# Another order of experts in the first half, with its biases as a stage of their own and the up weights split early

**Profile.** How to read it: one execution, slowest core, us unless ns; L and a number is a source line. 1 busy time by engine, 2 the same in 40 slices (tenths; PEclk the granted TensorE clock), 3 DMA queues, 4 the chain that set the end, 5 groups by cost and what they waited for, 6 DMA issues and landing times.

```text
span 186.8 us, 3346 instructions
## 1 busy us (share of the span) xinstructions
PE 130.7 (70%) x1188; PEld 108.5 (58%) x1188; DVE 97.4 (52%) x415; ACT 84.1 (45%) x228; POOL 27.3 (15%) x36
## 2 busy tenths in 40 slices
PE   0604993858974019700466499999969999999994
PEld 0403752647763016700344495988958879999983
DVE  0786277973548754477987520474386621311230
ACT  3123333766669861185646850074433622354200
POOL 8240210508000000000212000620420200000000
PEclk9999999555579556755556657899999999999999
DMA  5800692960000000000000000000000000000011
GB/s 173 278 0 0 191 268 52 222 250 4 7 0 0 0 0 4 2 0 0 0 0 2 0 4 0 0 2 0 4 0 0 4 0 0 0 5 0 0 57 55
DMA packets 8351, 7.39 MB, mean 40 GB/s; under 512 B 2016, under 2 KB 6656, under 8 KB 8336
## 3 DMA queue, kind: packets, MB, share of 16 engines
q1 hardware_dynamic: 7872, 6.54, 13.0%
q10 hardware_dynamic: 464, 0.66, 1.0%
HBM read 6.63 MB, written 0.56 MB: 38 GB/s over the span
## 4 chain that ended last, share of the span: by engine, by line
PE 56%; DVE 20%; ACT 16%; issue 3%; DMA 3%; POOL 1%; SPq 0%; DVEq 0%; POOLq 0%
PE bank L1410 17%; PE bank L1247 4%; PE bank L1386 4%; ACT qk L957 4%; PE bank L1387 3%; PE bank L1388 3%; PE bank L1216 3%; DMA xin<-x 3%; PE bank L1228 2%; PE bank L1294 2%; PE bank L1325 2%; PE bank L1279 2%; PE bank L1406 2%; PE bank L1307 2%; ACT L977 1%
## 5 line engine op out<-in xcount | busy, mean ns | idle before, releaser
L1410 PEld LDWEIGHTS bank<-wdn,probT 128*128 128x128 f32 x176 | 23.2, 208 | 1.5 <-issue 1.0
L1386 PE MATMUL bank<-x3hi,whi 128*128 128x512 f32 (+1 forms) x40 | 18.0, 451 | 7.9 <-ACT probT L1007 4.0
L1410 PE MATMUL bank<-wdn,probT 128*128 128x128 f32 x176 | 23.5, 291 | 0.0
L1007 ACT ACTIVATE probT<-bank,col 128x512 f32<-128x512 f32 (+1 forms) x24 | 15.1, 650 | 18.0 <-PE bank L1388 17.9
L1007 ACT ACTIVATE prob<-bank,col 128x512 f32<-128x512 f32 (+1 forms) x16 | 10.0, 634 | 20.6 <-PE bank L1388 20.5
L1387 PE MATMUL bank<-x3hi,wlo 128*128 128x512 f32 (+1 forms) x40 | 16.3, 407 | 0.0
L1388 PE MATMUL bank<-x3lo,whi 128*128 128x512 f32 (+1 forms) x40 | 16.3, 406 | 0.0
L1216 PE MATMUL bank<-cst,xn 128*128 128x128 f32 x16 | 4.1, 424 | 15.9 <-DVE xn L369 9.4
L1386 PEld LDWEIGHTS bank<-x3hi,whi 128*128 128x128 f32 x40 | 8.3, 207 | 10.6 <-issue 5.6
L1410 PE MATMUL bank<-wdn,prob 128*128 128x128 f32 x112 | 14.1, 278 | 0.0
L703 DVE SCALAR_TENSOR_TENSOR xn<-bank,bst,xn 128x128 f32<-128x128 f32 x20 | 5.8, 345 | 14.6 <-PE bank L1410 14.6
(11 more groups left out here) (212 smaller groups left out, 274.3 us busy)
## 6 DMA issues: line engine op xcount, KB each, us to landing
wraw<-w_up SPq DMA_DIRECT2D x5, 256.0 KB, 4.6
wdn<-w_down SPq DMA_DIRECT2D x5, 256.0 KB, 6.7
gain<-gain_dram SPq DMA_DIRECT2D x4, 256.0 KB, 5.1
wf<-w_f SPq DMA_DIRECT2D x1, 514.0 KB, 6.5
xin<-x SPq DMA_DIRECT2D x2, 256.0 KB, 4.0
xres<-x SPq DMA_DIRECT2D x8, 64.0 KB, 4.7
out<-xn SPq DMA_DIRECT2D x4, 128.0 KB, 1.9
prob<-w_ada ACTq DMA_DIRECT2D x1, 384.0 KB, 4.5
```

What stands on the lines that cost most here:

```text
L1007: act(hT[k % 2][:, g, c, live], bk(g, UP_BANKS[g][n])[:, live], ACT.Gelu_apprx_tanh, bias=col[:, K_EB1 + e * FC + c:K_EB1 + e * FC + c + 1 ...
L1386: mm(z, hi[:, c * P:(c + 1) * P], xhi, start=True, stop=False)
L1410: last = mm(d, hT[k % 2][:, g, c, t * P:(t + 1) * P], wdn[e][:, c, :], start=c == 0 and e < E, stop=c == FC - 1)
```

**Starting point.**

- median of 2 runs: 188.83 us (187.35 to 190.31)
- the profiled execution, its time: 189.01 us
- its span in the profile: 186.8 us
- mean granted TensorE clock: 0.816
- TensorE matmul busy: 130.7 us (70%)
- VectorE busy: 97.4 us (52%)
- ScalarE busy: 84.1 us (45%)
- GpSimd busy: 27.3 us (15%)
- TensorE busy from 117 to 140.5 us: 21.65 of 23.50 us
- TensorE busy from 140.5 to 176 us: 35.50 of 35.50 us

**Reference program.**

```python
w_be = ...            # softmax gate per sequence, top 2 of 4, renormalised
mask[1, L_head:L_head + L_wrist] = 0.0
mask[2, :L_head] = 0.0
for e in range(E):    # E = 4, H = 512
    h = gelu(context_c @ ew1[e] + eb1[e])
    y = h @ ew2[e] + eb2[e]
    out = out + w_be[:, e][:, None, None] * mask[e][None, :, None] * y
shared = gelu(context_c @ sw1 + sb1) @ sw2 + sb2
return out + shared   # and x = x + this
```

**Change tried.** In half 0 the shared expert comes first, and its `down` leaves the biases out; half 1 is as before. Half 0's biases become a stage of their own: four matmuls into its bank 3 behind its last expert, and one addition on VectorE. The sync queue loads all five up weights ahead of the small transfers into `xsq`, and GpSimd splits all five ahead of `place_v`. VectorE's `token_rows(0)` moves behind `branch_out(1, 1)`. Half 0's last `down` half moves ahead of `up(1, 4)`, and VectorE's `accumulate(0, 4)` ahead of `accumulate(1, 3)`.

```diff
-        SEQ = [[0, E, 1, 2, 3], [0, 1, 2, 3, E]]
+        SEQ = [[E, 0, 1, 2, 3], [0, 1, 2, 3, E]]
...
-            load_up(0)
+            load_up(SEQ[0][0])
+            sp.wait_ge(s["consts_in"], 16)
+            for e in SEQ[0][1:]:
+                load_up(e)
             sp.wait_ge(ln_vals[0], nth(LN_VALS, "mean"))
...
-            for e in SEQ[0][1:]:
-                load_up(e)
             sp.dma_start(wo[:], w_o).then_inc(s["wmlp_in"], 16)
...
-                    sp.wait_ge(s["moe_acc"][g], E + 1 + (i if SEQ[g][E] == E else 0))
+                    sp.wait_ge(s["moe_acc"][g], E + 2 if g == 0 else E + 1 + i)
...
-                        last = nc_v.tensor_tensor(h, y[:, a:a + GT // 2], h, ALU.add)
+                        if k:
+                            last = nc_v.tensor_tensor(h, y[:, a:a + GT // 2], h, ALU.add)
+                        else:
+                            last = nc_v.tensor_copy(h, y[:, a:a + GT // 2])
...
+            def biases(g):
+
+                v.wait_ge(s["moe_acc"][g], E + 1)
+                v.wait_ge(s["moe_y"][g], 2 * E + 3)
+                h = x3[:, T(g), :].rearrange("p t d -> p (t d)")
+                nc_v.tensor_tensor(h, bk(g, 3)[:, :], h, ALU.add).then_inc(s["moe_acc"][g], 1)
...
             modulation(1)
-            token_rows(0)
             hidden_clamp(1)
             feed_forward(1)
             branch_out(1, 1, "ff_ready", R_BF2, x1)
+            token_rows(0)
             accumulate(0, 1)
...
             accumulate(1, 2)
+            accumulate(0, 4)
             accumulate(1, 3)
-            accumulate(0, 4)
+            biases(0)
             accumulate(1, 4)
...
             start()
+            split_up(4)
             split_up(0)
-            split_up(4)
+            split_up(1)
+            split_up(2)
+            split_up(3)
             place_v(0)
             place_v(1)
-            split_up(1)
             root_squares(1, 0)
             gate_exp(0)
             root_y(1)
-            split_up(2)
             root_hidden(1)
             root_squares(1, 1)
-            split_up(3)
             gate_exp(1)
...
                     pe.wait_ge(s["identr_ready"], 1)
+                    if g:
+                        pe.wait_ge(s["wtT_ready"][g], 1)
...
                     if e == E:
-                        mm(d, wtT[:, g, t * P:(t + 1) * P], sel[0:E + 1, S_B2:S_B2 + D], start=True, stop=False)
-                        mm(d, x3hi[:, g, t * P:(t + 1) * P], identr[:], start=False, stop=False)
+                        if g:
+                            mm(d, wtT[:, g, t * P:(t + 1) * P], sel[0:E + 1, S_B2:S_B2 + D], start=True, stop=False)
+                        mm(d, x3hi[:, g, t * P:(t + 1) * P], identr[:], start=g == 0, stop=False)
...
+            def biases(g):
+
+                pe.wait_ge(s["wtT_ready"][g], 1)
+                pe.wait_ge(s["moe_acc"][g], E + 1)
+                for t in range(TG):
+                    last = mm(bk(g, 3)[:, t * D:(t + 1) * D], wtT[:, g, t * P:(t + 1) * P], sel[0:E + 1, S_B2:S_B2 + D],
+                              start=True, stop=True)
+                last.then_inc(s["moe_y"][g], 1)
...
             up(1, 3, 3, 4)
+            down(0, 4, 2, 4)
             up(1, 4, 0, 1)
             up(1, 4, 1, 2)
             down(1, 3, 0, 2)
             down(1, 3, 2, 4)
+            biases(0)
             up(1, 4, 2, 3)
             up(1, 4, 3, 4)
-            down(0, 4, 2, 4)
             down(1, 4, 0, 2)
             down(1, 4, 2, 4)
```

**Effect.** The edit cost 6.0% of the run time.

The kernel became slower: 198.65 us in the median (196.84 to 199.71, 11 runs) against 190.11 us (186.56 to 192.82, 10 runs) for the kernel before. The ratio is 1.060, 95% interval 1.053 to 1.067; it leaves out executions of either kernel that lie more than 1.5% above its fastest, so it is above the ratio of the medians, 1.045. The profiled execution took 196.84 us, the shortest of them; its span (from the first instruction to the last) is 194.7 us.

The account below looks back on a forecast made before the run. One serial chain until about 141 us, then TensorE without a gap to 184.1 us, so lengthening either is paid. Terms 2.3 + 1.1 + 1.9 = +5.3 us at most, taken as +4.4: 193.2 us, range 190 to 196.5.

Parts of the forecast that it names:

- Start: Layer-norm chain, normalisation and first modulation, about 12 to 20 us: four more GpSimd splits beside VectorE would cost +2.3 us.
- the count of blocked VectorE steps: At the kernel's start, two or three further VectorE steps would wait for GpSimd's splits: +2.3 us, fewer if weights land later.
- Middle: Around expert 0's down: accumulation ends near 135.1 us instead of 132.8, +2.3 us; less 1.2 it leaves +1.1 us.
- TensorE's wait for the token rows: Before expert 0's down: TensorE, ready near 126 us, idles some 4 us and starts near 130.3 us.
- the down's 32 matmuls: Expert 0's down on TensorE, after its wait for the token rows: its 32 matmuls take 3.7 us.
- The identity matmuls: In the shared expert's down, moved before the other half's quadratic stage, partly at the low clock: +1.0 us, within the +2.3.
- Its gain from moving the last split away: The GpSimd split at 135 us, which blocked two VectorE steps, the last 0.89 us, goes away: -1.2 us.
- Tail: TensorE's gapless stretch at the end: biases +1.2 us and exposed GELU +0.7 us, +1.9 us in the sum.
- the biases' stage: Biases, 0.41 us a tile, move into TensorE's gapless stretch at the end: +1.2 us.
- the GELU that nothing covers any more: At the end, the down step that covered the last GELU goes earlier: +0.7 us exposed.
- blocked steps that might fall into gaps: Some blocked VectorE steps may cost nothing, so the sum of +5.3 us at most was taken as +4.4 us.
- The rival: Weights land too late to hit the start's chain; 3 us of matmuls leave the second half's chain: 187 us, no separate chance.

**Why the prediction was wrong.**

**The direction and the places were right, the size was not.** The forecast was 193.2 us with a range of 190 to 196.5; the kernel took 198.65 us. The forecast added 4.4 us to 188.83 us, the median of two runs of the kernel before; over ten runs that median is 190.11, so 1.3 us of the miss are the starting point and 4.1 us the change. The main cause of the loss is VectorE's computation of the first half's token rows, moved behind the second half's branch output, while expert 0's down still waits for those rows: with that one call put back alone the kernel took 192.85 us instead of 198.65 (fastest runs 190.82 and 196.84). At equal clocks ahead of it the call costs 5.9 us by the traces: 4.3 us of waiting and 1.6 us of low clock behind the wait. The second cause is GpSimd's splits of the up weights beside VectorE's first normalisation: with the splits of experts 0 to 3 held back until the first modulation, and the loads left early, it took 195.77 us (fastest 192.46). With both edits it took 187.42 us, and the kernel before 191.00 us on the same chip (fastest 185.80 and 187.26). So no further large loss is needed to explain the result.

**Start: the step that failed is the count of blocked VectorE steps.** The forecast counted two or three more blocked steps and gave +2.3 us. In the trace six of the eleven small steps between SBUF operands and both groups of normalisation steps, which scale from SBUF to SBUF, ran into GpSimd's ten instructions, where two small steps had done so in the kernel before. Those instructions follow each other within 0.1 us: about one or two VectorE steps got in at each boundary, and then one waited up to 1.2 us. The two groups of normalisation steps alone grew from 1.18 to 3.74 us together. In a profile with the same splits where the transfers were on time, the first transposes started 3.4 us later than before (18.68 against 15.24 us); in the profiled execution of the kernel after, 5.3 us later (20.52 us). So the blocked steps cost 3.4 us where 2.3 were counted. The further 1.8 us came with the late landing of `w_ada`, the modulation's weights, which was ready at 7.6 us in that execution and at 5.8 us in the kernel before. Of five profiles with the new order of loads, two had it late and three on time. The four up loads that the change moves ahead did not delay it: in both late profiles they were issued behind its landing (from 8.24 us on against 7.61, and from 8.27 on against 7.93). What did is open.

The Trainium skill, in "SBUF — State Buffer", section "Who interferes with whom", states that VectorE and GpSimd share one port pair, that whichever issues first keeps it for the whole instruction, and that a VectorE instruction with at most one SBUF input contends only in its two-port modes. The trace agrees: an addition with one operand in PSUM took 0.41 us beside a split and 0.40 without one, while smaller steps with two SBUF operands took up to 1.23 us instead of 0.17.

**Middle: the wait was foreseen, the low clock behind it was not.** The forecast put TensorE's wait for the token rows at some 4 us; the trace has 4.14. The forecast then took the down's 32 matmuls at 3.7 us, the duration read at full clock. In all three profiled kernels that kept the wait they took 5.3 to 5.4 us, at a granted clock of 0.69 or 0.70; in the two without the wait they took 3.7 us at 1.00. So 1.6 us were missing from the sum. The identity matmuls, moved ahead of the second half's quadratic stage, were put at +1.0 us: the stretch from that half's second normalisation to the quadratic stage grew from 12.70 us (at 0.68) to about 15.0 us in three profiles where the clock was 0.63, and took 12.22 us in the profiled execution of the kernel after, where it was 0.78. How much of those 2.3 us is the matmuls and how much the clock is not separated. So what the middle costs depends on the execution: +1.4 us in that one, and +4.15 us (38.12 against 33.97) in another with the same wait but a lower clock. The forecast was +1.1; that the profiled execution comes so near to it is luck, as its higher clock ahead of the wait made up for the low clock behind it. Its gain from moving the last split away, 1.2 us, was right: the step that had been held there takes 0.17 us instead of 0.89, and from the end of expert 0's accumulation to the x3 transposes it is now 6.5 us instead of 7.7.

**Tail: near.** The forecast had +1.2 us for the biases' stage and +0.7 us for the GELU that nothing covers any more. The stage from the x3 transposes to the last addition grew by 2.16 us; the biases' matmuls take 1.1 us, and TensorE waits 0.84 us for the last GELU. The 1.2 us does not follow from the 0.41 us a tile that the forecast names, which is 1.6 us for four tiles; as a stage of their own, back to back, the matmuls were faster than that. With the biases' matmuls moved into that wait, the end was 1.1 us shorter, in one run.

**The estimate was then cut.** The terms summed to +5.3 us, and 0.9 us were taken off for blocked steps that might fall into gaps. The reverse was so: more steps were blocked than counted. By the trace the terms were +5.3 us for the start, -1.0 us up to the second normalisation (most of it in the attention stage, 26.78 us at a granted clock of 0.69 against 27.61 us at 0.62), +1.4 us and +2.2 us, together 7.9 us of span. The medians differ by 8.5 us.

**The rival** held that the weights would land late enough to spare the start, and that the matmuls taken from the second half's chain would pay, for 187 us. The first half did not hold: GpSimd's splits ran from 10.29 to 20.39 us, over the whole chain. The second half holds in part: with the token rows in their old place, the down of expert 0 is 3.2 us shorter than the shared expert's down that stood there (3.74 against 6.92 us), which is more than the 2.3 us by which the stretch ahead grew. As the change was made, the wait for the token rows ate it.

**What to carry to other kernels.**

Before a small operation is moved behind a longer one on its engine, look for every wait on its result, buffer reuse included: here the down no longer needed the token rows as data, but it wrote the bank from which they are read, and 0.68 us of work begun some 6 us later cost 5.8. Long runs of GpSimd work belong beside VectorE work that reads PSUM, not beside a chain of small SBUF steps: with four of the five splits begun 7 us later, beside the projections' PSUM reads, the two normalisation groups were back at 0.60 and 0.58 us, and the stage beside the splits took 26.32 us, as before (26.36). When a forecast creates a wait on TensorE, price the work behind it at the low clock as well.

**What was not expected of the hardware.**

Behind a wait of 4.1 us the granted clock of the following 5.4 us was 0.69 to 0.70 every time, three of three, and 1.00 at the same place in both profiles without the wait. But a fall needs no wait: later in two of the profiles TensorE had been busy for 7.00 of 7.00 us when its clock fell, to a mean of 0.70 over the next 5.4 us in the run with the biases moved and of 0.62 over the next 4.5 us in the run with the splits alone held back. TensorE can also be busy without a gap and stay low: over the 15.0 us between the second normalisation's transposes and the quadratic stage it was busy for all of 15.0 us and was granted 0.63, and in the profile with the token rows put back the same 70 or 71 instructions ran in 11.0 us at 0.87. None of the edits touches that stretch, and it moved the time by up to 4 us from one profile to the next. It was short (11.0 and 12.2 us) in the two profiles with `w_ada` late and 15.0 us in the three with it on time; whether the two hang together is open. Compare executions of such a kernel stage by stage, with the clock beside each.
